# Energy matmuls of an attention kernel restricted to the 32 rows that hold their two heads

**Profile.** The page is one execution under the profiler, slowest core; times in us unless marked ns, Lnnn a source line. Parts: engine busy times, 40 slices in busy tenths (PEclk is TensorE's granted clock), DMA queues, the critical chain, the costliest instruction groups (busy, mean ns, idle before and its releaser), DMA issues.

```text
span 1148.0 us, 20964 instructions
## 1 busy us (share of the span) xinstructions
PE 934.6 (81%) x6354; PEld 661.7 (58%) x6354; DVE 742.9 (65%) x1968; ACT 504.7 (44%) x1636; POOL 210.6 (18%) x235
## 2 busy tenths in 40 slices
PE   1788888888888888888853968858788799999998
PEld 0455555555555555555532857748667476767676
DVE  3677877776777776787766578687795433333333
ACT  1666665665665665665542434343333211111121
POOL 7301110110110110110123815509040000000000
PEclk9899999999999999999985988879889799999999
DMA  5322212212212212211200000000000000000000
GB/s 197 96 73 72 59 48 72 61 47 72 69 38 72 72 36 72 72 47 61 72 22 1 1 2 0 0 0 0 0 0 0 0 1 10 1 10 0 9 0 9
DMA packets 19453, 42.20 MB, mean 37 GB/s; under 512 B 2592, under 2 KB 14272, under 8 KB 19168
## 3 DMA queue, kind: packets, MB, share of 16 engines
q1 hardware_dynamic: 18720, 37.62, 11.1%
q10 hardware_dynamic: 576, 4.22, 1.0%
q0 software_dynamic: 128, 0.02, 0.0%
HBM read 40.80 MB, written 1.05 MB: 36 GB/s over the span
## 4 chain that ended last, share of the span: by engine, by line
PE 56%; DVE 28%; issue 8%; POOL 3%; DVEq 2%; DMA 2%; ACT 0%; SPq 0%; POOLq 0%
PE bank L632 10%; PE bank L454 10%; PE bank L644 10%; PE bank L548 6%; DVE mx L867 6%; PE bank L468 5%; DVE nlold L923 5%; PE bank L461 2%; DVE pT L886 2%; PE bank L541 2%; DMA x_all<-in_x 1%; PE bank L582 1%; DVE nl L916 1%; DVEq L876 1%; PE bank L510 1%
## 5 line engine op out<-in xcount | busy, mean ns | idle before, releaser
L689 ACT ACTIVATE pr<-bank,mx 128x399 f32<-128x399 f32 (+1 forms) x518 | 217.5, 430 | 201.2 <-DVE mx L867 201.1
L454 PE MATMUL bank<-kTm,qbd 128*128 128x404 f32 x518 | 230.6, 540 | 0.0
L461 PEld LDWEIGHTS bank<-ident,pr 128*101 128x101 f32 x1024 | 137.0, 170 | 159.7 <-issue 103.2
L461 PE MATMUL bank<-ident,pr 128*101 128x128 f32 x1024 | 160.2, 280 | 83.2 <-DVE pT L886 67.7
L867 DVE TENSOR_REDUCE mx<-bank 128x1 f32<-128x404 f32 x259 | 146.1, 572 | 104.7 <-PE bank L454 104.5
L363 POOL TENSOR_TENSOR qbd<-qT,head 128x1024 f32<-128x1024 f32 x34 | 64.7, 1903 | 481.6 <-PE bank L454 466.1
L644 PEld LDWEIGHTS bank<-w,hT 128*128 128x128 f32 x1024 | 118.7, 192 | 13.4 <-issue 13.4
L632 PE MATMUL bank<-xn2T,w 128*128 (+1 forms) x256 | 120.5, 618 | 0.0
L644 PE MATMUL bank<-w,hT 128*128 128x128 f32 x1024 | 118.8, 275 | 0.0
L792 ACT ACTIVATE hT<-bank,b_s 128x512 f32<-128x512 f32 x64 | 44.0, 687 | 163.5 <-PE bank L632 163.5
L689 ACT ACTIVATION_READ_ACCUMULATOR pr<-bank,mx 128x1 f32 x518 | 106.1, 205 | 0.0
(11 more groups left out here) (275 smaller groups left out, 1343.3 us busy)
## 6 DMA issues: line engine op xcount, KB each, us to landing
hk<-in_ctxT SPq DMA_DIRECT2D x34, 598.5 KB, 3.7
cw<-in_ctxT SPq DMA_DIRECT2D x34, 202.0 KB, 2.4
mk<-in_mask SPq DMA_DIRECT2D x34, 202.0 KB, 3.3
w<-in_W ACTq DMA_DIRECT2D x2, 2048.0 KB, 11.7
out<-acc SPq DMA_DIRECT2D x4, 256.0 KB, 2.3
mask<-in_mask SPq DMA_DIRECT2D x1, 149.6 KB, 17.0
b2bd<-in_b POOLq DMA_DIRECT2D x4, 4.0 KB, 6.0
wq<-in_WqT SPq DMA_DIRECT2D x1, 64.0 KB, 11.4
```

Source lines behind the costliest of these rows:

```text
L454: pe.matmul(EB[p][:, 0:W], qbd[s][:, 2 * p:2 * p + 2, :], kTm[s][:], start=True, stop=True).then_inc(s_E, 1)
L461: mm = pe.transpose(TB[p % 2][0:KS, r * P:r * P + P], pr[p % 4][:, r * KS:r * KS + KS], ident[:])
L689: ins = act.activation(pr[p % 4][:, lo:hi], EB[p][:, lo:hi], ACT.Exp, bias=mx[s][:, p:p + 1], accum_out=mx[s][:, k * PAIRS + p:k * PAIRS + ...
```

**Old kernel.**

- median time, 3 runs: 1149.7 us (1148.55 to 1153.9)
- span of the profiled execution: 1148.0 us
- mean granted TensorE clock: 0.931
- busy share: TensorE, VectorE, ScalarE, GpSimd: 81%, 65%, 44%, 18%
- attention loop, 45 to 570 us: TensorE busy: 444.52 of 525 us, clock 0.97
- memory block, 570 to 880 us: TensorE busy: 228.72 of 310 us, clock 0.85
- experts, 880 to 1148 us: TensorE busy: 248.91 of 268 us, clock 0.95

**Task.**

```python
def _L0_xattn_ref(values, keys, query, mask, Wq, Wk, Wv, Wo, bo):   # HEADS = 16, HEAD_DIM = 8
    v = _split_heads(values @ Wv.T)
    k = _split_heads(keys @ Wk.T)
    q = _split_heads(query @ Wq.T)
    energy = jnp.einsum('bhqd,bhkd->bhqk', q, k)
    energy = jnp.where(mask == 0, jnp.float32(1e-20), energy)
    attention = jax.nn.softmax(energy / jnp.sqrt(jnp.float32(HEAD_DIM)), axis=3)
    out = jnp.einsum('bhqk,bhkd->bhqd', attention, v)
    out = out.transpose(0, 2, 1, 3).reshape(B, Sq, E)
    return out @ Wo.T + bo
...
x = x + _L0_xattn_ref(ctx_1024, ctx_1024, _layernorm(x), mask, ...)
x = x + _L0_attn_ref(_layernorm(x), ...)
x = x + _L0_ffn_ref(_layernorm(x), ...)
```

**Change tried.** The energy matmul of pair `p` takes partitions `r` to `r + 31` of both operands, with `r = 32 * (p // 2)`, instead of all 128. Pairs 0 and 1 use rows 0 to 31, pairs 2 and 3 rows 32 to 63, and so on. The rows left out are zero in `qbd` for that pair. The order of the instructions and all waits stay.

```diff
             def energy(s, p):
-                pe.matmul(EB[p][:, 0:W], qbd[s][:, 2 * p:2 * p + 2, :], kTm[s][:], start=True, stop=True).then_inc(s_E, 1)
+                r = 32 * (p // 2)
+                pe.matmul(EB[p][:, 0:W], qbd[s][r:r + 32, 2 * p:2 * p + 2, :], kTm[s][r:r + 32, :], start=True, stop=True).then_inc(s_E, 1)
```

**Effect.** Run time went up by 5.2%.

The kernel with 32-row energies takes 1210.9 us, against 1151.8 us for the kernel before in the same series: ratio 1.0519, 95% interval 1.0493 to 1.0545. It is slower. The span of its profiled execution is 1209.1 us and its mean granted TensorE clock 0.863, where the kernel before had 1148.0 us and 0.931.

What follows compares the result with a forecast made beforehand. Bound by TensorE and VectorE taking turns in the attention loop, 32 items of about 17 us. Chain savings of 0.4 to 0.8 us less switches net 0.2 to 0.6 us an item, 6 to 20 us: 1138 us, range 1113 to 1158.

Steps and rivals of the forecast that it cites:

- An energy does not get shorter by using fewer rows: In the attention loop, each energy still streams 404 columns twice, 0.68 us.
- Going between full-array and 32-row work costs about 0.1 to 0.2 us each way: Energies between full-array transposes in the attention loop: some ten new switches of 0.1 to 0.2 us an item.
- The small selection products run beside energy 2: From energy 2 through energy 3: products (rows 0 to 23) under energies (rows 32 to 63), 1.46 us instead of 2.29.
- A net gain of 0.2 to 0.6 us an item: Attention loop: 0.4 to 0.8 us saved on the chain less switch costs, 6 to 20 us in all.
- the going on the chain: Only the switch ahead of energy 0, 0.1 to 0.2 us, lies on the chain; the others eat TensorE's idle.
- A shorter idle time may spare half-clock stretches: In every second item, some half-clock stretch may go, where four transposes took 1.08 us instead of 0.65; no total given.
- The way named to the other side: Switches of 0.2 us each way on eight energies delay transposes; item grows 0.5 us, 1166 us; slower by over 0.5%: 0.20.

Runs made afterwards that it cites:

- over both halves: Against the kernel before, every energy takes the 64 rows of its half of the heads instead of all 128: 1161.6 us.
- high: Against the kernel before, energies always on rows 64 to 127, pairs 0 to 3 repeating the products of pairs 4 to 7: 1165.7 us.
- low: Against the kernel before, energies always on rows 0 to 63, pairs 4 to 7 repeating the products of pairs 0 to 3: 1180.4 us.

**Why the prediction was wrong.**

The main cause of the slowdown is TensorE's clock. Once the energies, by the page about half of TensorE's busy time in the attention loop before (230.6 of 444.5 us), drive 32 rows instead of 128, the granted clock drops to its lower level (1.2 instead of 2.4 GHz) for 23.9 us out of every 75.1 us of the loop, where before it dropped for 3.4 us at a time, eight times in the loop. Two of each four items (an item is one window of 404 keys, one of 32 in the loop) stretch from 16.6 us to 19.3 and 22.9 us. That is all of the 61 us: items at full clock take 16.35 to 16.58 us, no more than before.

That it is the rows, and neither idle time nor the alternation of tiles, is shown by three runs. With energies on rows 0 to 64 of query blocks that are not zero there, which leave the schedule at full clock exactly as it was (item 16.60 us, energy 0.68 us, idle 2.18 us), the kernel took 1214.6 us against 1151.2. With TensorE's idle time in the 32-row kernel filled by other matmuls it took 1214.3 us and stood at half clock for 20 us with TensorE busy for 20.00 of them, while the kernel before with the same filler had longer pauses left (0.85 against 0.47 us) and kept full clock. And with energies on 64 rows, which cost the same alternation of tiles (1.49 us for an energy and its transposes), the clock was 0.99 and the time 1161.6 us. The Trainium skill, page "TensorE: Matmul & The Clock Gate", section "What's actually happening", says that a monitor sets the clock by how busy TensorE has been. The trace agrees for the kernel before, whose short drops went when its 2.19 us of idle time an item were filled except for 0.85 us (1137.9 us against 1150.5); it differs for the 32-row kernel, busy all the time at half clock, and there the measurement decides.

Point by point:

- An energy does not get shorter by using fewer rows: right. At full clock its two instructions of 404 columns still take 0.84 us in the records, as before. The same page of the Trainium skill, section "Why this matters for your kernels", says that a matmul on 32 rows takes the time of one on 128 and that only running tiles side by side gains; both show here, in these 0.84 us and in a selection product that starts 0.01 us after energy 2.
- Going between full-array and 32-row work costs about 0.1 to 0.2 us each way: right. An energy and its transposes take 1.48 us instead of 1.11. The Trainium skill, page "TensorEngine Tiling (Array Packing)", section "Key Properties", says that changing the kind of tile drains TensorE; these 0.37 us for two changes agree with it.
- The small selection products run beside energy 2: right. From energy 2 to the transposes after energy 3 it is 1.55 us instead of 2.29.
- A net gain of 0.2 to 0.6 us an item: mis-sized. It was 0.02 to 0.25 us. One term is the going on the chain, forecast as 0.1 to 0.2 us ahead of energy 0 alone: from pair 7's transposes to energy 2 it is now 326.08 - 321.87 = 4.21 us, and was 315.36 - 311.44 = 3.92 us, 0.29 more. At energy 0 it is 0.20 us, as forecast (0.09 us ahead of it and 0.11 us between its two instructions); the other 0.09 us lie at the change back, from energy 1 to the transpose of the maxima, which the sum left out. The other is that TensorE's 0.74 us do not reach VectorE whole. These are VectorE's maxima of energy 3, one in the kernel before and two in the kernel after:

```profile
317.85 0.58 DVE L867 TENSOR_REDUCE mx<-bank 128x1 f32<-128x404 f32 x1 [0.93 <-PE bank L454]
```

```profile
311.68 0.58 DVE L868 TENSOR_REDUCE mx<-bank 128x1 f32<-128x404 f32 x1 [0.64 <-PE bank L455]
...
327.87 0.58 DVE L868 TENSOR_REDUCE mx<-bank 128x1 f32<-128x404 f32 x1 [0.24 <-PE bank L455]
```

  Counted from the start of energy 2 (315.36, 309.49 and 326.08 us) they come after 2.49, 2.19 and 1.79 us. In every second item 0.3 us arrive and the 0.29 us of the going eat them: 16.58 us. In the others 0.7 us arrive, and the slower alternation, 4 x 1.48 us from energy 3 to energy 7, takes most of the rest; that last part is read from the traces and was not tried by itself.
- A shorter idle time may spare half-clock stretches: this is the step that failed. The idle time did shrink, from 2.19 us to 1.55 and 1.79 us, and the stretches grew sevenfold, from 3.4 to 23.9 us. The prediction tied them to idle time alone and gave the clock no price on the side of the loss; how many rows the energies drive was not in the sum. It also took the short stretch to come in every second item; it came eight times in the 32 items, so that all of them together were worth 12.6 us (1137.9 us with the idle time filled, against 1150.5).
- The way named to the other side, TensorE using up its slack at full clock (1166 us): not what happened. At full clock the items did not grow. With 64 rows, where the products no longer run beside energy 2, something of the kind can be seen: items of 17.19 us and 1161.6 us in all, at a clock of 0.99.

What stays open is the law between 32 and 128 rows. 64 rows in a half-array tile kept the clock at 0.99 over most of the loop (1161.6 us over both halves, 1165.7 high, 1180.4 low), while 65 rows of the full array, one more, held it at 0.86 (1214.6 us). They differ in the kind of tile, but also in the length of an item (17.19 against 16.60 us) and in idle time (1.55 against 2.18 us), and no run held these equal. The 32-row and 64-row versions share the alternation of tiles, but their items too differ in length (16.35 to 16.58 us against 17.19). Which rows are used is not it: 32 rows always at rows 96 to 127 took 1209.1 us.

**What to carry to other kernels.**

Before cutting the rows of matmuls that make up much of TensorE's time, ask what the cut buys besides rows: columns set the time, so it buys only what can run side by side, and here that was 0.02 to 0.25 us an item. Against it stands the granted clock, which must be read behind every such change, stretch by stretch: a kernel can show TensorE busier, with the same waits, and lose 5% in half-clock stretches. Where short drops of the clock follow a known idle spot, full-array filler work in that spot can pay for itself, as it did in the kernel before (1137.9 us against 1150.5).

**What the runs showed of the hardware.**

- The granted clock depends on the rows that matmuls drive, not only on busy time: half clock for 20 us at a busy share of 100%, with energies on 32 rows; and with 65 rows in an otherwise unchanged schedule, over 12 us. It is not a plain matter of more rows, more clock: 64 rows in half-array tiles had 0.99, 65 rows of the full array 0.86.
- Weights of zero on all 128 rows do not count as less work: with them in half of the energies the kernel took 1153.7 us against 1151.2 us, at the loop clock of before, 0.97.
- Two f32 matmuls in different 32-row groups start 0.01 us apart (energy 2 at 309.49 us, the selection product at 309.50) and run side by side, without any change in the order of the instructions.
